# An attention layer's first stage and lead-in in a new order, with repeated score products in the lead-in

## What was changed

The weights of the key side are loaded and folded first, and each side's bias columns (`beta`) have their own place and bank. Both halves of chunk 0's K are split ahead of tau. Each x load moves ahead of its chunk's tau rows. The loads of group 0 are cut into four slices of 512 columns, behind the tau loads of chunks 1 to 4; those of group 1 move to the second block. The score units done early go from 30 to 28 and are spread over more places. In the lead-in TensorE issues three pairs of score products whose results nobody reads behind each unit. The first reciprocal of the denominators comes one step later.

```diff
-def group_load(eng, g, done, only=range(GROUP_DMAS)):
...
-    for n in only:
+    for n in range(GROUP_DMAS):
...
-            eng.dma_start(dst[base + DK * r:base + DK * (r + 1), g % 2].bitcast(F32),
-                          src[parts[r], b, heads].rearrange("h d l -> d h l")).then_inc(done, 16)
+            eng.dma_start(dst[base + DK * r:base + DK * (r + 1), g % 2, :, cols].bitcast(F32),
+                          src[parts[r], b, heads, :, cols].rearrange("h d l -> d h l")).then_inc(done, 16)
...
+loads_of = lambda groups: 16 * GROUP_DMAS * (NQ + groups - 1)
...
-PRE_STEP = {5: (2, 2, 2, 0), 6: (2, 2, 2, 0), 7: (4, 4, 4, 6)}
+PRE_STEP = {4: (0, 0, 0, 0, 0, 0, 2), 5: (0, 0, 1, 1, 1, 1, 1), 6: (0, 0, 1, 1, 1, 1, 1), 7: (2, 2, 2, 2, 2, 2, 4)}
...
-        for s, side in enumerate("qk"):
+        for s in (1, 0):
+            side = "qk"[s]
+            sp.dma_start(proj[:, s, CT:], t[f"proj{side}"].rearrange("(a p) o -> p a o", p=P)[:, CT:]).then_inc(w_loaded[s], 16)
             sp.dma_start(conv[:, s], t[f"conv{side}"].rearrange("(a p) t c -> p a t c", p=P)).then_inc(w_loaded[s], 16)
-            sp.dma_start(proj[:, s], t[f"proj{side}"].rearrange("(a p) o -> p a o", p=P)).then_inc(w_loaded[s], 16)
-            sp.dma_start(w_in[:, s], t[f"w{side}"].rearrange("(a p) i -> p a i", p=P)).then_inc(w_loaded[s], 16)
-        sp.dma_start(biases[:], t["biases"]).then_inc(w_loaded[1], 16)
+            sp.dma_start(proj[:, s, :CT], t[f"proj{side}"].rearrange("(a p) o -> p a o", p=P)[:, :CT]).then_inc(w_in_loaded, 16)
+            sp.dma_start(w_in[:, s], t[f"w{side}"].rearrange("(a p) i -> p a i", p=P)).then_inc(w_in_loaded, 16)
+        sp.dma_start(biases[:], t["biases"]).then_inc(w_in_loaded, 16)
...
         for n in range(NCHUNK):
             b, lo = n // NQ, n % NQ * CH
+            if n + 2 < NCHUNK:
+                sp.wait_ge(conv_done, 8 * n + 8)
+                sp.wait_ge(x_ready, n + 1)
+                x_load(sp, n + 2)
             sp.wait_ge(td_ready, n + 1)
             sp.dma_start(tau_rows[b, :, lo:lo + CH], td[0:H, :]).then_inc(tau_stored, 16)
-            if n == NQ:
-                sp.wait_ge(k_stored, 16 * CT * n)
-                sp.wait_ge(q_stored, 16 * CT * n)
-                sp.wait_ge(d_stored, 16 * n)
-                group_load(sp, 0, group_loaded, range(GROUP_DMAS // 2))
             sp.wait_ge(tau_stored, 16 * (n + 1))
             if n > 0:
                 sp.wait_ge(q_evac, CT * n)
             for o in range(CT):
                 src = tau_rows[b, 2 * HG * o:2 * HG * (o + 1), lo:lo + CH].unsqueeze(1).broadcast_to([2 * HG, DK, CH])
                 sp.dma_start(tau_r[:, o], src).then_inc(tau_loaded, 16)
+            if 0 < n <= NQ:
+                sp.wait_ge(k_stored, 16 * CT * n)
+                sp.wait_ge(q_stored, 16 * CT * n)
+                sp.wait_ge(d_stored, 16 * n)
+                group_load(sp, 0, group_loaded, slice((n - 1) * CH, n * CH))
             for o in range(CT):
                 sp.wait_ge(k_split, CT * n + o + 1)
                 store_parts(k_parts, k_sp, n, o, k_stored)
-            if n == NQ:
-                group_load(sp, 0, group_loaded, range(GROUP_DMAS // 2, GROUP_DMAS))
-            if n == NQ + 2:
-                sp.wait_ge(group_loaded, 16 * GROUP_DMAS)
-                group_load(sp, 1, group_loaded)
-            if n + 2 < NCHUNK:
-                if n > 0:
-                    sp.wait_ge(conv_done, 8 * n + 8)
-                else:
-                    sp.wait_ge(conv_done, 8)
...
         act.wait_ge(bias_set, 1)
+        for o in range(CT):
+            k_highs(0, o)
         for n in range(NCHUNK):
...
-            if n == 0:
-                k_highs(n, 0)
...
-            k_highs(n, 1)
+            if n > 0:
+                k_highs(n, 1)
...
+        split_low(0)
+        m_split(1, 0)
+        dve.wait_ge(wv_loaded, 32)
+        high(nc.vector, wv_p[:, 0], wv_t[:]).then_inc(wv_high, 1)
+        dve.wait_ge(wv_high, 1)
+        low(nc.vector, wv_p[:, 1], wv_t[:], wv_p[:, 0]).then_inc(wv_ready, 1)
+        dve.wait_ge(dw_loaded, 16 * N_DW)
+        tap(0, 0, range(8))
+        m_split(0, 1)
+        side_bias_of(1, 0)
         tap(0, 2, range(8))
-        dve.wait_ge(beta_full, 1)
-        link = chain(dve, dve_chain)
-        beta = ps[:, 6, 0:2 * CT * 3].rearrange("p (g k) -> p g k", k=3)
...
+        for o in range(CT):
+            k_lows(0, o)
...
         for n in range(NCHUNK):
             more = n + 1 < NCHUNK
+            if n == 0:
+                v_bias(n, 0)
             if more:
                 tap(n + 1, 0, range(4))
-            k_lows(n, 0)
+            pre_max(n, 0)
+            if n > 0:
+                k_lows(n, 0)
             if more:
                 tap(n + 1, 0, range(4, 8))
-            k_lows(n, 1)
-            v_bias(n, 0)
-            pre_max(n, 0)
+            pre_max(n, 1)
+            if n > 0:
+                k_lows(n, 1)
+                v_bias(n, 0)
+            else:
+                side_bias_of(0, 1)
+            pre_max(n, 2)
             if more:
                 split_low(n + 1)
                 tap(n + 1, 2, range(4))
+            pre_max(n, 3)
             v_bias(n, 1)
-            pre_max(n, 1)
+            pre_max(n, 4)
             if more:
                 tap(n + 1, 2, range(4, 8))
             dve.wait_ge(d_high, n + 1)
             low(nc.vector, d_sp[32:32 + H, 1], td[32:32 + H], d_sp[32:32 + H, 0]).then_inc(d_split, 1)
             q_scale(n, 0)
+            pre_max(n, 5)
             q_scale(n, 1)
-            pre_max(n, 2)
             q_lows(n, 0)
             q_lows(n, 1)
-            pre_max(n, 3)
+            pre_max(n, 6)
...
-        pe.wait_ge(m_out, 4 * TAPS)
-        pe.wait_ge(wv_ready, 1)
-        pe.wait_ge(dw_loaded, 16 * N_DW)
+        beta(1, 0)
+        pe.wait_ge(m_out, 2 * TAPS)
         for n in range(NCHUNK):
             pe.wait_ge(x_ready, n + 1)
             for o in range(CT):
                 if n > 0:
                     pe.wait_ge(q_evac, CT * (n - 1) + o + 1)
                 project(n, 1, o, k_full)
+                pre_scores(n, o)
+            if n == 0:
+                pe.wait_ge(wv_ready, 1)
             values(n, 0)
-            pre_scores(n, 0)
+            pre_scores(n, 2)
             if n == 0:
+                pe.wait_ge(m_out, 4 * TAPS)
+                pe.wait_ge(dw_loaded, 16 * N_DW)
                 pointwise(0)
             pe.wait_ge(k_split, CT * n + 1)
             project(n, 0, 0, q_full)
+            pre_scores(n, 3)
+            if n == 0:
+                beta(0, 1)
             values(n, 1)
-            pre_scores(n, 1)
+            pre_scores(n, 4)
             pe.wait_ge(k_split, CT * n + 2)
             project(n, 0, 1, q_full)
-            pre_scores(n, 2)
+            pre_scores(n, 5)
             if n + 1 < NCHUNK:
                 pointwise(n + 1)
-            pre_scores(n, 3)
+            pre_scores(n, 6)
...
+    WARM = 3
...
             for s in range(PRE, lead_in):
                 s_item(s)
+                for m in range(WARM):
+                    for half in range(2):
+                        r = rows_of(half, K_S)
+                        nc.tensor.matmul(ps[:, st_bank(half), :], q_set[r, 0, 0, 0:P], k_set[r, 0, 0, 0:CH], start=True, stop=True)
...
-                if i % NQ == 0 and 0 < g < NG - 1:
+                if i % NQ == 0 and g < NG - 1:
                     sp.wait_ge(st_full, TILES * i)
                     group_load(sp, g + 1, group_loaded)
```

More of the change, by code:

```diff
@@ L151, in layer_kernel, with group_load @@
         dve_chain = sem("dve_chain")
-        def group_load(eng, g, done, only=range(GROUP_DMAS)):
+        def group_load(eng, g, done, cols=slice(0, L)):
             b, h0 = g // (H // HG), g % (H // HG) * HG
-            for n in only:
+            for n in range(GROUP_DMAS):
                 half, r = n // (GROUP_DMAS // 2), n % (GROUP_DMAS // 2)
@@ L162, in group_load @@
                     r %= TERMS
-                    eng.dma_start(dst[base + DK * r:base + DK * (r + 1), g % 2].bitcast(F32),
-                                  src[parts[r], b, heads].rearrange("h d l -> d h l")).then_inc(done, 16)
-                else:
-                    eng.dma_start(k_set[base + ROW_AUG:base + ROW_AUG + 2, g % 2].bitcast(F32), delta_parts[:, b, heads, :]).then_inc(done, 16)
+                    eng.dma_start(dst[base + DK * r:base + DK * (r + 1), g % 2, :, cols].bitcast(F32),
+                                  src[parts[r], b, heads, :, cols].rearrange("h d l -> d h l")).then_inc(done, 16)
+                else:
+                    eng.dma_start(k_set[base + ROW_AUG:base + ROW_AUG + 2, g % 2, :, cols].bitcast(F32),
+                                  delta_parts[:, b, heads, cols]).then_inc(done, 16)
+        loads_of = lambda groups: 16 * GROUP_DMAS * (NQ + groups - 1)
         UNITS = HH * TT * NQ
@@ L197, in s_unit @@
             if u == 0 and j % NQ == 0:
-                pe.wait_ge(group_loaded, 16 * GROUP_DMAS * (g + 1))
```

(84 more changed lines are left out.)

## The computation

```python
q_in = linear(x, Wq_w, Wq_b).transpose(0, 2, 1)
Q3 = conv1d(q_in, convq_w, convq_b, (1, 1))
Q_cat = concatenate([q_in, Q3], axis=1).transpose(0, 2, 1)
Q = linear(Q_cat, qproj_w, qproj_b).reshape(b_, l_, H, DK).transpose(0, 2, 1, 3)
# K in the same way from Wk, convk, kproj; V = linear(x, Wv_w, Wv_b)
tau = sigmoid(conv1d(gelu(conv1d(x_conv, tau1_w, tau1_b, groups=D)), tau2_w, tau2_b))
# delta in the same way from del1, del2
scores = einsum('bhqd,bhkd->bhqk', Q, K) / sqrt(DK) * tau[..., None] + delta[:, :, None, :]
out = einsum('bhqk,bhkd->bhqd', softmax(scores), V)
x = layernorm(x + linear(out, out_w, out_b))
x = layernorm(x + mxfp4_linear(x, weight, bias, delta_w, delta_act))
```

## Where the time went without the edit

| | before |
|---|---|
| time, median of 3 | 1752.77 us |
| lowest and highest | 1752.22 and 1756.05 us |
| the profiled execution's own time | 1766.56 us |
| its span | 1764.8 us |
| TensorE (PE) busy | 1666.5 us, 94% |
| VectorE (DVE) busy | 1536.4 us, 87% |
| ScalarE (ACT) busy | 1326.3 us, 75% |
| last unit of the lead-in begins | 305.55 us into the span |

### Its profile

One profiled execution on the slowest core, in us unless ns is written; L12 is line 12 of the kernel. 1 busy time (PEld: TensorE's weight loads), 2 busy tenths in 40 slices (PEclk: granted clock), 3 DMA queues, 4 the chain that ended last, 5 costly groups with the idle time before them and its releaser, 6 DMA issues.

```text
span 1764.8 us, 33391 instructions
## 1 busy us (share of the span) xinstructions
PE 1666.5 (94%) x13876; PEld 751.7 (43%) x13876; DVE 1536.4 (87%) x1618; ACT 1326.3 (75%) x2401; POOL 74.2 (4%) x133
## 2 busy tenths in 40 slices
PE   7899796999999999999999999999999999999775
PEld 7577563333333333333333333333333333334564
DVE  5477578799999999999999799999999999963896
ACT  3587451788888888888888688888888888876433
POOL 3000003000000000000000000000000000010110
PEclk8899896899999999999999799999999999988988
DMA  3257682000330060006003200422060000001331
GB/s 107 75 143 143 133 157 82 2 14 8 43 46 8 8 81 8 9 11 78 14 8 47 44 8 8 51 41 73 14 81 8 8 8 14 8 10 39 115 120 48
DMA packets 45160, 84.71 MB, mean 48 GB/s; under 512 B 8496, under 2 KB 20400, under 8 KB 41904
## 3 DMA queue, kind: packets, MB, share of 16 engines
q1 hardware_dynamic: 43152, 82.48, 22.4%
q10 hardware_dynamic: 1856, 0.09, 0.1%
HBM read 51.36 MB, written 30.67 MB: 46 GB/s over the span
## 4 chain that ended last, share of the span: by engine, by line
PE 60%; DVE 19%; ACT 2%; DMA 1%; issue 1%; SPq 0%; ACTq 0%; POOL 0%; DVEq 0%
PE ps L797 26%; PE ps L784 20%; DVE mx L212 15%; PE ps L202 11%; DMA z_rows<-ev 1%; PE ps L856 1%; ACT y L911 1%; ACT o_sb L911 0%; DVE work L1019 0%; DVE small L1014 0%; PE ps L862 0%; PE ps L771 0%; DVE stats L993 0%; PE ps L828 0%; DVE xq L1031 0%
## 5 line engine op out<-in xcount | busy, mean ns | idle before, releaser
L212 DVE TENSOR_REDUCE mx<-ps 128x2 f32<-128x1024 f32 x1024 | 1232.6, 1223 | 62.2 <-PE ps L202 52.7
L934 ACT ACTIVATE e<-ps 128x512 f32<-128x512 f32 x2048 | 1110.7, 596 | 218.2 <-PE ps L784 178.2
L797 PE MATMUL ps<-e,v_grp 128*32 128x256 f32 x8192 | 667.7, 398 | 0.0
L784 PE MATMUL ps<-q,k 52*128 52x512 f32 x2048 | 530.4, 507 | 3.8 <-ACT e L934 3.6
L202 PE MATMUL ps<-k,q 50*128 50x512 f32 x2048 | 426.1, 410 | 21.8 <-DVE mx L212 17.7
L784 PEld LDWEIGHTS ps<-q,k 52*128 52x128 f32 x2048 | 201.0, 186 | 439.6 <-ACT e L934 412.4
L797 PEld LDWEIGHTS ps<-e,v_grp 128*32 128x32 f32 x8192 | 162.7, 108 | 364.9 <-issue 206.6
L202 PEld LDWEIGHTS ps<-k,q 50*128 50x128 f32 x2048 | 201.2, 191 | 49.7 <-DVE mx L212 46.5
L584 PE MATMUL ps<-x_p,m_p 128*128 128x512 f32 x576 | 151.8, 423 | 19.5 <-DVE k_sp L448 12.6
L584 PEld LDWEIGHTS ps<-x_p,m_p 128*128 128x128 f32 x576 | 115.9, 205 | 55.0 <-issue 14.7
L438 DVE SCALAR_TENSOR_TENSOR hid<-x_c,dw_w,hid 128x512 f32<-128x512 f32 x128 | 88.8, 747 | 43.2 <-ACT hid L381 43.2
(11 more groups left out here) (115 smaller groups left out, 655.0 us busy)
## 6 DMA issues: line engine op xcount, KB each, us to landing
k<-k_parts SPq DMA_DIRECT2D x48, 256.0 KB
q<-q_parts SPq DMA_DIRECT2D x48, 256.0 KB
k_parts<-k_sp SPq DMA_DIRECT2D x16, 512.0 KB, 5.7
q_parts<-q_sp SPq DMA_DIRECT2D x16, 512.0 KB, 4.9
att<-ev SPq DMA_DIRECT2D x32, 256.0 KB
x_c<-in_x_t SPq DMA_DIRECT2D x8, 514.0 KB, 6.1
tau_r<-tau_rows SPq DMA_DIRECT2D x16, 256.0 KB
x_in<-in_x SPq DMA_DIRECT2D x8, 512.0 KB, 3.8
```

Source lines behind the costliest of these rows:

```text
L212: nc.vector.tensor_reduce(mx[:, j % 2, :, jh, qt, kc], ps[:, b0:b0 + 2, :], AX.X, ALU.max).then_inc(s_free, 1)
L784: nc.tensor.matmul(ps[:, st_bank(n), :], k_set[r, g % 2, jh, kt * P:(kt + 1) * P], q_set[r, g % 2, jh, lo:lo + CH], start=True, stop=True) ...
L797: last = nc.tensor.matmul(ps[32 * h:32 * (h + 1), 0, PVW * part:PVW * (part + 1)], v_grp[:, kt, h, :], e[:, x % E_BUFS, h * CH + PVW * par ...
L934: nc.scalar.activation(e[:, x % E_BUFS, h * CH:(h + 1) * CH], ps[:, st_bank(n), :], ACT.Exp).then_inc(e_ready, 1)
```

## Expected

TensorE was taken to bound the first stage, 289.7 us long, where not stopped. Gains of 35 - 2.3 - 2 + 6, or 37 us, less 3 for remaining stops, gave 1719 us, 8 times in 10 between 1706 and 1735.

## Timing with the edit

New time over old: 0.9761, so faster.

| | before | after |
|---|---|---|
| time, median | 1754.41 us | 1713.70 us |
| lowest and highest | 1752.22, 1758.92 us | 1709.64, 1715.31 us |
| ratio, 95% interval | | 0.9761, 0.9733 to 0.9790 |
| the profiled execution's own time | 1766.56 us | 1709.64 us |
| its span | 1764.8 us | 1707.8 us |

The change takes 2.4% off, 42 us by the ratio. The two spans differ by 57.0 us, more than the times do: the profiled execution of before was 12 us slower than its median and that of after 4 us faster, so the traces overstate the gain. Every line number from L153 on has moved (L202 is now L205, L584 L605, L604 L625, L784 L813, L797 L826).

A forecast was written before the change was run, and what follows sets the result against it.

The forecast's parts named there:

- The term for the last chunk: Chunk 7 of the first stage: moving group 1's loads to the second stage ends ScalarE's 10.9 us wait, some 11 us gone.
- stops from the sliced loads: Chunks 1 to 4: 14 short loads each on one queue leave some stops, 3 us taken off the gain.
- The main cause: Chunk 5: group 0's loads, issued ahead of tau rows and x load, stop it; reordered, 41.3 falls to 25.3 us, 16 gone.
- The head: Start of the first stage: splitting both halves of K without vector taps between ends TensorE's 8.2 us stop; 8 us counted.
- Two units fewer done ahead of the lead-in: Lead-in, bound by VectorE at 1.15 us per maximum: two units fewer done ahead add 2.3 us.
- The repeated pairs of score products in the lead-in: Lead-in: they hide under VectorE at full clock, cost 2 us for the start, and the kept-up clock returns about 6.

## Review

### Why the prediction was right, and where its steps were not

The forecast was 1719 us, between 1706 and 1735; measured 1713.7. The range held it, and part of that is luck. The term for the last chunk came out near its size for another reason than I gave (11 us said, 9.8 in the traces, about 2 of them from the loads that I named). I took 3 us off for stops from the sliced loads, and no trace shows them: chunks 2 to 4 carried these loads and took 23.3 to 23.4 us each, as before. And one cost, the first reciprocal of the denominators, was left out.

**The main cause, the order of transfers on the sync queue: right, and right in size for chunk 5.** I said that the loads of the first group of heads, issued ahead of the small tau rows and of the next x load, stopped chunk 5 of the first block's eight (0 to 7) for 16 us. With only the queue's order changed, chunk 5 took 25.8 us and not 41.3, 15.5 gained in the trace; this is the largest single piece of the gain. (I had read five score units into the old chunk 5. It has six, worth 0.4 us.) In time this edit alone gave a ratio of 0.9935 (0.9900 to 0.9969), 11 us. Together with the first reciprocal of the denominators moved a step later it gave 0.9856 (0.9820 to 0.9892), 25 of the change's 42 us. That is more than the 11 and the 5 us of the two edits each alone; the intervals (19 to 32, 5 to 18 and 1 to 9 us) leave room for it, so in time the queue's own share is known only to within several us.

**Chunk 7, the last: the wrong wait.** I read ScalarE's 10.9 us wait for a delta store as time on the path, and gave 11 us to moving the second group's loads. Four traced kernels have the old order of score units (a unit is two products of TensorE and a maximum over them on VectorE). In the two with those loads in chunk 6 ScalarE waited 10.9 and 10.3 us, and from chunk 7 to the lead-in it took 49.2 and 47.9 us. In the two without them ScalarE did not wait at all, and the stretch took 44.9 and 48.0 us: 2 us less by the means. The 47.9 and the 48.0 belong to two kernels that differ in the queue's order alone. ScalarE's wait was slack. The 3 us between 44.9 and 48.0 are TensorE's clock: two sets of 18 products took 4.47 us each in the one and 6.0 in the other. What stopped TensorE there were VectorE's maxima, since the score units stood in blocks of four and of ten (0.3 to 1.5 us of idle time before each unit from the third of a block on). In all four kernels that spread them, mostly in twos, with two fewer in chunk 7, the stretch took 39.4 us, 7 less than those without the loads, and the sets of 18 took 4.47. Two maxima of 1.15 us are 2.3 of this; the rest I put down to the spread and the clock that it keeps up, which was not tried by itself.

**The head: right, 8 us said.** An 8.2 us stop of TensorE in chunk 0 was to go when both halves of K are split earlier. With chunk 0's split of K put back in the changed kernel, the 8.2 us stop came back, chunk 4 ended 9.8 us later and the kernel took 1722.1 us, 8 more by the medians, with intervals that overlap a little. The 11.0 between the traces of before and after holds some chance: in the four traces with the old head chunk 4 ended between 169.7 and 174.2 us, in the three with the new one between 162.4 and 166.0.

**Two units fewer done ahead of the lead-in: right.** With 17 units and no repeated pairs the lead-in took 18.65 us, with the 15 of before 16.4: 2.25 for the 2.3 said.

**The repeated pairs of score products in the lead-in: right in kind.** I said 6 us back and 2 paid. Without them the first loop turns took 5.9 us longer and the lead-in was 1.1 shorter. By the times it is 3 us (1716.9 against 1713.7), which the intervals don't separate from nothing.

**The step left out: the first reciprocal.** The diff moves the first reciprocal of the denominators one step later, and the sum gave that no time. In the three traced kernels with the earlier place VectorE waited 1.5 to 1.7 us for the denominators' loads, then took 1.75 for the reciprocal, and with no maxima coming TensorE idled 2.4 to 2.6 us. Its clock fell to the half (0.50) and stayed there for a while with work at hand. The clock line of the page before, TensorE's first row behind the stop, and the windows (stretch, length, busy time of PE, PEld, DVE, ACT and POOL with counts, then PEclk, DMA share, GB/s):

```profile
PEclk8899896899999999999999799999999999988988
```

```profile
990.32 0.54 PE L202 MATMUL ps<-k,q 50*128 50x512 f32 x2 [2.42 <-DVE mx L212]
```

```profile
985.00:990.00 5.00, 2.90 (x26) 1.03 (x26) 3.48 (x4) 3.56 (x7) 0.42 (x2) 1.00 0.12 26
990.00:995.00 5.00, 4.68 (x25) 1.56 (x25) 2.80 (x4) 1.25 (x3) 0.00 (x0) 0.56 0.02 6
995.00:1000.00 5.00, 5.00 (x34) 1.60 (x32) 2.92 (x3) 2.85 (x6) 0.00 (x0) 0.50 0.01 2
1000.00:1005.00 5.00, 5.00 (x34) 1.65 (x28) 3.13 (x3) 2.41 (x5) 0.00 (x0) 0.50 0.00 0
1005.00:1010.00 5.00, 5.00 (x28) 1.97 (x30) 2.53 (x3) 2.87 (x6) 0.00 (x0) 0.50 0.00 0
1010.00:1020.00 10.00, 10.00 (x67) 3.07 (x63) 7.20 (x6) 5.42 (x11) 0.00 (x0) 0.60 0.08 29
```

The step, from one set of maxima to the next, took 54.2 us, not 40.3; with that line alone moved, it and the next step together took 81.7 us and not 94.5. The sign was in the page of before all along, as the 7 among the 9s of the clock line. In time the line alone gave a ratio of 0.9970 (0.9946 to 0.9994), 5 us.

**What stays open.** Of the 57.0 us between the traces, 8.3 lie behind the last set of maxima: before, the clock was 0.74 over 40 us there, after 1.00. The dip follows a 1.2 us stop of TensorE at 1568 us:

```profile
1569.50 0.30 PE L771 MATMUL ps<-ident_f,nm_pad 128*128 128x128 f32 x1 [1.22 <-POOL nm_pad L87]
```

The kernel with only the reciprocal moved has the same stop of 1.22 us there and stayed at 1.00. Of eight traced kernels only two showed the dip, the one before and the one with the queue's order alone. Both have the earlier reciprocal, but so has a third, without the dip; nothing in the edits explains it. And the parts, taken by the times, have intervals of 4 us and more on either side; only the traces order them finely, and each is one execution.

### What to carry to other kernels

Small transfers that someone waits for go ahead of bulk loads on the same queue, and bulk loads go in slices; look at the time from issue to use, not at the wait alone. Before a wait is priced, see who waits for the one that waits: ScalarE's 10.9 us were slack while TensorE's many waits of 0.3 to 1.5 us for VectorE were the path. In a kernel that TensorE bounds, a dip in the clock row marks a stop worth finding: a halt of VectorE of some 3 us cost up to 13 us in a trace, and about 5 us by the times.

### What the runs showed of the hardware

The time at the half clock after a stop varied widely. In the kernel before, TensorE worked from 306.1 to about 321.9 us without a pause over 0.3 us and still at 0.50; with the queue's order alone this lasted from 283.5 to about 305.7 us, 22 us, with the same products and stops ahead of it. In other places it was short: with the repeated pairs, the lead-in's units ran at the half clock only from 254.2 to 258.1 us. With the reciprocal put back in the changed kernel, it was about 6 us and not some 27, behind a stop of 2.60 us against 2.42 before. The changed kernel also fell back once more, when the first exponentials began. Its TensorE rows there, eight products with V at the half clock (1.08 us) and at the full one (0.64):

```profile
275.09 2.45 PE L813 MATMUL ps<-q,k 52*128 52x512 f32 x5 [0.46 <-ACT e L967]
...
278.91 1.08 PE L826 MATMUL ps<-e,v_grp 128*32 128x256 f32 x8
...
282.64 0.64 PE L826 MATMUL ps<-e,v_grp 128*32 128x256 f32 x8
```

The Trainium skill, "TensorE: Matmul & The Clock Gate", section "What's actually happening", calls the half rate the default state, which activity releases. The traces agree that the clock has two levels and rises under work; how long TensorE worked on at the lower one went from 4 to some 27 us here, and no run tells why.
